# Cross-attention with two dense layers on eight cores: second-layer weights loaded and cast at other steps

## The chip, the cores and the metric

One Trainium2 chip; the kernel runs on all 8 of its cores as one program, each core with its own rows of the input. The metric is the device time of the slowest core in microseconds (us), as the median of several executions.

## The reference, cut to what matters

Batch 4, 256 rows of width 256 each. First a gated 16-head cross-attention (heads of 16), then a block of two cross-attention layers over the same context, each with 16 heads of width 128, and at the end two dense layers, 256 to 1024 and back:

```
x = hidden + tanh(gate) * attention16(hidden, layer_norm(ctx)) @ Wo.T
for l in (1, 2):
    h = layer_norm_l(x)
    x = x + softmax(q(h) @ k(ctx).T / sqrt(128)) @ v(ctx) @ wo_l + bo_l
h = layer_norm_mlp(x)
out = x + gelu(h @ w_fc1 + b_fc1) @ w_fc2 + b_fc2
```

Each of q, k and v is 256 to 2048; k and v have one extra position, a bias.

## The kernel before, in words

Each core has 128 query rows of one batch entry and that entry's whole context of 256 rows. Values are kept in 32 bits; where a product needs the precision, both factors are split into a rounded high part (`...H`) and the rest (`...L`), and TensorE makes three products (`three_passes`, L264 to L268). A weight's high part is a cast, its low part a subtraction on GpSimd (POOL).

The program is written out by hand, engine by engine, with semaphores between them; each engine takes its instructions in the order written. There are 8 pairs of heads per layer, and one **step** per pair: steps 0 to 7 are the first layer, 8 to 15 the second. In a step `p` of the second layer

- TensorE (PE) makes the scores of pair p (`scores`, L579), transposes the probabilities of pair p-1 (L515), fills in a projection of keys or values for a later step (`STEP_FILL`, L94 to L97), projects the queries of pair p+2 (L445), makes the output product of pair p-2 (`output`, L612) and the values product of pair p-1 (L607). The scores of pair p wait until the exponentials of pair p-1 have been read out of the same bank (`s_exp`, L584); the transposes wait for the normalised probabilities (`s_norm`, L509); the output product waits for the low parts of the attended values (`a_lo`, L622) and of the output weights (`wo_lo`, L623).
- ScalarE (ACT) makes the exponentials (L748), which wait for the maxima, and the high parts.
- VectorE (DVE) takes, in this order: the low parts of pair p-2 (`values_lo`, aL, L939, from step 10), the maxima of pair p (nb, L899), the low part of the queries of p+1 (qL, L931), then, once the exponentials are there, the reciprocal (rs, L903) and the normalisation (pr, L906), the cast of the step's half of the output weights (woH, L946), the step's fill (v, L915, or kL, L922), and in steps 10 to 13 one quarter of the cast of the second dense layer's weights (w2H, L1051).
- POOL takes the low part of the step's half of the output weights (woL, L1122), in step 8 the sum of the residual rows (xb, L1156), the step's low part of key or value weights (wkL, wvL, L1113, by `SPLITS`, in steps 8 to 11 one half each), and in steps 10 to 13 the low part of the quarter of w2 that DVE has cast in that step (w2L, L1161).

SyncE (SP) issues the loads in one list, sorted by the number of a step, and each load waits until its buffer is free. The output weights of a step have one half of one buffer: step p's load waits for the low part of step p-2 (L349, L350). Before, the load of w2 (1 MB) stands at step 5 and that of w1 (1 MB) at step 7, where it is behind a load of query weights.

Of the kernel before, what the change touches and what calls it, by code (L numbers as in the profile page):

```python
# [47 lines left out]
QUADS = LAYERS * HEADS // QUAD  # L48
# [4 lines left out]
LP = HEADS // 2  # L53
# [8 lines left out]
KSLOTS = 5  # L62
PT_SLOTS = 4
WSLOTS = 2
W2_AT, W2_PARTS = 10, 4


C_LN = 0
# [64 lines left out]
def build_program(nc, x_rows, x_t, ctx_rows, ctx_t, mask_rows, cols, ident_in, w0q, w0k, w0v, w0o,  # L133
                  wv, wk, wq, wo, bv_rows, out_rows, w1, w2, out):
    with ExitStack() as ctx:
# [151 lines left out]
        def split_count(n, halves):  # L287

            return n // WSLOTS * 2 + halves
# [25 lines left out]
        @block.sync  # L315
        def _(sp):
            def load_wv(n):
                if n >= 2:
                    sp.wait_ge(wv_hi[(n - 2) % WSLOTS], split_count(n - 2, 2))
                    sp.wait_ge(wv_lo[(n - 2) % WSLOTS], split_count(n - 2, 2))  # L320
                sp.dma_start(wv_raw[:, n % 2, :], wv[n]).then_inc(d_wv[n % 2], 16)

            def load_wk(n):
                if n >= 2:
                    sp.wait_ge(wk_hi[(n - 2) % WSLOTS], split_count(n - 2, 2))
                    sp.wait_ge(wk_lo[(n - 2) % WSLOTS], split_count(n - 2, 2))
                sp.dma_start(wk_raw[:, n % 2, :], wk[n]).then_inc(d_wk[n % 2], 16)

            def load_wk_pair(n, h):
                sp.dma_start(weight_half(K, quad_view(wk_raw[:, n, :]), h),  # L330
                             weight_half(K, quad_view(wk[n]), h)).then_inc(d_wk_pair[n][h], 16)

            def load_beta(n):
                if n >= BSLOTS:
                    sp.wait_ge(v_add, TT * (n - BSLOTS) + TT)
                if n == 0:
                    sp.wait_ge(d_rows_out, 16)
                src = beta_rows[0, n]
                sp.dma_start(beta[:, n % BSLOTS, :], bass.AP(tensor=src.tensor, offset=src.offset, ap=[
                    [QUADS * QW, BCOPIES], [0, P // BCOPIES], [1, QW]])).then_inc(d_beta[n % BSLOTS], 16)  # L340

            def load_wq(n):
                if n >= 2:
                    sp.wait_ge(q_mm, 2 * (n - 2) + 2)
                sp.dma_start(wq_raw[:, n % 2, :], wq[n]).then_inc(d_wq[n % 2], 16)

            def load_wo(n, h):
                if n >= 1:
                    sp.wait_ge(wo_hi, 2 * n + h - 1)  # L349
                    sp.wait_ge(wo_lo, 2 * n + h - 1)  # L350
                sp.dma_start(half(wo_raw, h), half(wo[n], h)).then_inc(d_wo[h], 16)


            def load_rows():
                sp.dma_start(flat(rows_b[:, :, :]), bass.AP(tensor=out_rows.tensor, offset=out_rows.offset,
                                                            ap=[[0, P], [1, (LAYERS + 1) * HID]])).then_inc(d_rows, 16)

            def load_w1():
                sp.wait_ge(x_add, 1)
                sp.dma_start(flat(w1_s[:, :, :]), w1).then_inc(d_w1, 16)  # L360

            def load_w2():
                sp.wait_ge(x_add, 1)
                sp.dma_start(flat(w2_s[:, :, :]), w2).then_inc(d_w2, 16)

            sp.dma_start(flat(c_rows[:, :, :]), ctx_rows).then_inc(d_crows, 16)
            sp.dma_start(x[:, :], x_rows).then_inc(d_x, 16)
            sp.dma_start(prm[:, :], cols).then_inc(d_prm, 16)
            sp.dma_start(flat(w0q_s[:, :, :]), w0q).then_inc(d_w0q, 16)
            sp.dma_start(flat(w0k_s[:, :, :]), w0k).then_inc(d_w0k, 16)  # L370
            sp.dma_start(flat(w0v_s[:, :, :]), w0v).then_inc(d_w0v, 16)
            load_wk_pair(0, 0)
            load_wk_pair(0, 1)
            sp.wait_ge(beta_done, 1)
            sp.dma_start(bass.AP(tensor=beta_rows.tensor, offset=beta_rows.offset, ap=[
                [BW, BPARTS], [QUADS * QW, BCOPIES], [1, BW]]),
                beta_s[:, :].unsqueeze(1).to_broadcast([BPARTS, BCOPIES, BW])).then_inc(d_rows_out, 16)
            load_wk_pair(1, 0)
            load_wk_pair(1, 1)
            load_wv(0)  # L380
            load_beta(0)
            load_wv(1)
            sp.dma_start(flat(w0o_s[:, :, :]), w0o).then_inc(d_w0o, 16)
            load_beta(1)

            done_at = {item[:2]: step for step in sorted(SPLITS) for item in SPLITS[step]}
            later = [(2 * (n - 1) + h, load_wo, n, h) for n in range(1, QUADS) for h in range(2)]
            for n in range(2, QUADS):
                later += [(done_at[V, n - 2], load_wv, n), (BETA_AT[n], load_beta, n),
                          (done_at[K, n - 2], load_wk, n), (2 * (n - 2) - 1, load_wq, n)]  # L390
            later += [(-8, load_wq, 0), (-6, load_wq, 1), (-5, load_wo, 0, 0), (-5, load_wo, 0, 1)]
            later += [(5, load_w2), (7, load_w1), (-4.5, load_rows)]
            for step, load, *quad in sorted(later, key=lambda entry: entry[0]):
                load(*quad)
            sp.wait_ge(f2_add, 1)
            sp.dma_start(out, res[:, :]).then_inc(d_out, 16)
            sp.wait_ge(d_out, 16)
# [479 lines left out]
        def _(dve):  # L877
# [140 lines left out]
            for l in range(LAYERS):  # L1018
                first, last = l * LP, (l + 1) * LP - 1
                if l == 0:  # L1020
                    dve.wait_ge(o0_mm, 1)
                    dve.scalar_tensor_tensor(x[:, :], o_ps[:, 0:HID], prm[:, C_GATE:C_GATE + 1], x[:, :],
                                             ALU.mult, ALU.add).then_inc(x_add, 1)
                else:
                    dve.wait_ge(o_mm, l * LP)
                    dve.wait_ge(xb_add, l)
                    dve.tensor_tensor(x[:, :], o_ps[:, 0:HID], xb[:, :], ALU.add).then_inc(x_add, 1)
                dve.wait_ge(x_add, l + 1)
                norm_stats([x[:, :]], TT + l)
                norm_root(l + 1, 1)  # L1030
                norm_scale(l + 1, [x[:, :]], [xn[:, :]])
                fill_lo(END_FILL[l]["output"] + END_FILL[l]["norm"])
                query_lo(first)
                fill_lo(END_FILL[l]["queries"])
                for p in range(first, min(last + 2, PAIRS - 2)):
                    if first + 2 <= p < last:
                        values_lo(p - 2)
                    if p <= last:
                        maxima(p)
                    if p < last:  # L1040
                        query_lo(p + 1)
                    if last <= p <= last + 1:
                        values_lo(p - 2)
                    if p <= last:
                        normalise(G0 + p)
                        split_wo_hi(p // 2, p % 2)
                    fill_lo(STEP_FILL[p] if p <= last else END_FILL[l + 1]["transposes"])
                    if W2_AT <= p < W2_AT + W2_PARTS:
                        i = p - W2_AT
                        dve.wait_ge(d_w2, 16)  # L1050
                        dve.tensor_copy(w2_part(w2H, i), w2_part(w2_s, i)).then_inc(w2_hi, 1)  # L1051
                    if p == last + 1:
                        values_lo(p - 1)
                        fill_lo(END_FILL[l + 1]["values"])

            p = PAIRS - 1
# [40 lines left out]
        def _(pool):  # L1097
# [52 lines left out]
            for l in range(LAYERS):  # L1150
                for p in range(l * LP, (l + 1) * LP):
                    if p < PAIRS - 1:
                        split_wo_lo(p // 2, p % 2)
                    if p % LP == 0:
                        pool.wait_ge(x_add, l + 1)
                        pool.tensor_tensor(xb[:, :], x[:, :], rows_b[:, l, :], ALU.add).then_inc(xb_add, 1)  # L1156
                    splits_lo(p)
                    if W2_AT <= p < W2_AT + W2_PARTS:
                        i = p - W2_AT
                        pool.wait_ge(w2_hi, i + 1)  # L1160
                        pool.tensor_tensor(w2_part(w2L, i), w2_part(w2_s, i), as_f32(w2_part(w2H, i)),  # L1161
                                           ALU.subtract).then_inc(w2_lo, 1)
                    if p % 2 == 1 and p // 2 + KSLOTS < QUADS:
                        key_bias(p // 2 + KSLOTS)
# [69 lines left out]
```

## Time and profile before

| what | us |
|---|---|
| median of 3 runs | 151.32 (151.19 to 151.44) |
| the profiled execution, its own time | 150.23 |
| its span, slowest core (core 6) | 148.4 |
| the other cores' spans | 146.7 to 148.2 |

The profiled execution's time is its slowest core's span and 1.8 us around it. The granted clock of TensorE was 1.00 on all cores. In the rows further on, a start is in us from the start of the span, L is a line of the kernel, and what stands in brackets is how long the engine had been idle and what released it. A line with x2 or more is several instructions in one.

### The profile page before, as it was taken

Reading aid. Unit: us, or ns where it says so; the run is one execution under the profiler, and the core shown is the slowest. Engines: PE = TensorE matmul, PEld = TensorE weight load, DVE = VectorE, ACT = ScalarE, POOL = GpSimd, SP = SyncE. Lnnn points to the kernel's source line nnn. Section 1 sums busy time; section 2 is a strip of 40 time slices with the busy share of each in tenths; the row PEclk is TensorE's granted clock in tenths of the full one; section 3 lists DMA queues with packets and bytes.
Section 4 is the critical chain, followed back from the end, with each engine's and each line's share of the span. In section 5 each row is a group of like instructions: output and inputs, shape, how many; then the busy total and the mean of one; then the engine's idle time right before and its main releaser. Section 6 shows DMA issues by size and latency. Waiting matters only on the chain.

```text
span 148.4 us, 3289 instructions; the slowest of 8 cores (146.7 to 148.4 us)
## 1 busy us (share of the span) xinstructions
PE 141.5 (95%) x1084; PEld 128.2 (86%) x1084; DVE 102.7 (69%) x325; ACT 102.4 (69%) x276; POOL 72.4 (49%) x81
## 2 busy tenths in 40 slices
PE   6889999999999999999999999999999997999992
PEld 5787987777787999999899899999899996979992
DVE  0628758887666588867898757468888889943571
ACT  4448879977997568779967665757887765636550
POOL 3046785483693015666999920004869946300000
PEclk9999999999999999999999999999999999999999
DMA  4898998679996088387955973009753221000001
GB/s 116 171 284 203 226 294 242 253 213 332 189 321 211 4 157 199 96 242 213 298 187 151 316 231 116 4 0 351 202 175 131 71 71 47 28 0 0 4 0 35
DMA packets 9745, 23.69 MB, mean 160 GB/s; under 512 B 1088, under 2 KB 2816, under 8 KB 9472
## 3 DMA queue, kind: packets, MB, share of 16 engines
q1 hardware_dynamic: 9504, 23.41, 54.5%
q8 instruction: 9, 0.15, 0.4%
q10 hardware_dynamic: 224, 0.07, 0.2%
q14 instruction: 8, 0.07, 0.2%
HBM read 23.21 MB, written 0.26 MB: 158 GB/s over the span
## 4 chain that ended last, share of the span: by engine, by line
PE 56%; DVE 20%; issue 9%; ACT 8%; DMA 4%; SPq 1%; ACTq 0%; DVEq 0%
PE ring L445 7%; PE ring L266 6%; ACT pr L748 6%; PE ring L268 6%; PE ring L267 6%; PE a_ps L607 6%; DVE pr L906 5%; PE pt_ps L515 4%; DMA w0q_s<-w0q 4%; PE ring L691 3%; DVE nb L899 3%; DVE s L978 2%; PE o_ps L266 2%; PE o_ps L268 2%; PE o_ps L267 2%
## 5 line engine op out<-in xcount | busy, mean ns | idle before, releaser
L1122 POOL TENSOR_TENSOR woL<-wo_raw,woH 128x512 fp32r<-128x512 f32 x15 | 19.5, 1303 | 37.5 <-DVE woH L946 37.5
L1113 POOL TENSOR_TENSOR wvL<-wv_raw,wvH 128x512 fp32r<-128x512 f32 x16 | 20.4, 1285 | 6.2 <-ACT wvH L738 6.2
L1113 POOL TENSOR_TENSOR wkL<-wk_raw,wkH 128x512 fp32r<-128x512 f32 x16 | 20.3, 1288 | 4.6 <-ACT wkH L738 4.6
L906 DVE TENSOR_SCALAR_CACHE_REDUCE pr<-pr,rs 128x256 f32<-128x256 f32 x48 | 21.1, 477 | 0.8
L748 ACT ACTIVATE pr<-sc,nb 128x257 f32<-128x257 f32 x32 | 14.9, 475 | 6.1 <-DVE nb L899 5.8
L266 PE MATMUL ring<-ctxH,wkH 128*128 128x256 f32 x64 | 19.1, 299 | 0.0
L756 ACT ACTIVATE pt<-pt_ps 128x512 f32<-128x512 f32 x24 | 14.2, 592 | 5.4 <-PE pt_ps L515 5.4
L268 PE MATMUL ring<-ctxH,wkL 128*128 128x256 f32 x64 | 17.8, 279 | 0.0
L267 PE MATMUL ring<-ctxL,wkH 128*128 128x256 f32 x64 | 17.8, 278 | 0.0
L445 PE MATMUL ring<-hT,wq_raw 128*128 128x128 f32 x128 | 16.9, 275 | 0.0
L607 PE MATMUL a_ps<-pt,v 128*128 128x128 f32 x120 | 16.0, 276 | 0.8 <-DVE aL L939 0.8
L922 DVE SCALAR_TENSOR_TENSOR kL<-ring,kH 128x512 fp32r<-128x512 f32 x16 | 11.0, 688 | 8.2 <-ACT kH L763 8.2
L445 PEld LDWEIGHTS ring<-hT,wq_raw 128*128 128x128 f32 x128 | 15.8, 191 | 0.3
L607 PEld LDWEIGHTS a_ps<-pt,v 128*128 128x128 f32 x120 | 14.6, 191 | 1.4 <-issue 1.4
L515 PE MATMUL pt_ps<-ident,pr 128*128 128x128 f32 x96 | 15.1, 279 | 0.7 <-DVE pr L906 0.2
L783 ACT ACTIVATE aH<-a_ps,prm 128x128 fp32r<-128x128 f32 x30 | 9.4, 366 | 7.0 <-PE a_ps L607 6.9
L266 PE MATMUL ring<-wvH,ctxH 128*128 128x512 f32 x32 | 13.8, 431 | 0.0
L515 PEld LDWEIGHTS pt_ps<-ident,pr 128*128 128x128 f32 x96 | 10.6, 141 | 3.5 <-DVE pr L906 2.7
L903 DVE RECIPROCAL rs<-sm 128x2 f32<-128x2 f32 x24 | 4.0, 166 | 13.0 <-ACT pr L748 12.9
L267 PE MATMUL ring<-wvL,ctxH 128*128 128x512 f32 x32 | 12.6, 395 | 0.0
L268 PE MATMUL ring<-wvH,ctxL 128*128 128x512 f32 x32 | 12.6, 395 | 0.0
L266 PEld LDWEIGHTS ring<-ctxH,wkH 128*128 128x128 f32 x64 | 12.0, 188 | 0.2
(132 smaller groups left out, 377.6 us busy)
## 6 DMA issues: line engine op xcount, KB each, us to landing
wv_raw<-wv SPq DMA_DIRECT2D x8, 512.0 KB, 7.7
wq_raw<-wq SPq DMA_DIRECT2D x8, 512.0 KB, 6.5
wo_raw<-wo SPq DMA_DIRECT2D x16, 256.0 KB, 4.7
wk_raw<-wk SPq DMA_DIRECT2D x6, 512.0 KB, 7.6
beta<-beta_rows SPq DMA_DIRECT2D x8, 256.0 KB
w_s<-w SPq DMA_DIRECT2D x2, 1024.0 KB, 8.7
wk_raw<-wk SPq DMA_DIRECT2D x4, 256.0 KB, 6.8
w0o_s<-w0o SPq DMA_DIRECT2D x1, 512.0 KB, 11.0
```

Of the source, the lines that this page charges most:

```text
L266: pe.matmul(dst, lhs[0], rhs[0], start=first, stop=False)
L267: pe.matmul(dst, lhs[0], rhs[1], start=False, stop=False)
L268: return pe.matmul(dst, lhs[1], rhs[0], start=False, stop=last)
L445: mm = pe.matmul(dst[:, h * P:(h + 1) * P], wq_raw[:, n % 2, c:c + HD], hT[:, kt, :], start=kt == 0, stop=kt == KT - 1)
L515: mm = pe.transpose(pt_ps[:, c:c + P], pr[:, s % 2, h, tt * P:(tt + 1) * P], ident[:, :])
L607: mm = pe.matmul(heads_bank(p, h), v[:, n % VSLOTS, tt, hh * HD:(hh + 1) * HD], pt[:, (G0 + p) % PT_SLOTS, (h * TT + tt) * P:(h * TT + tt ...
L748: e = act.activation(pr[:, s % 2, h, 0:width], src[:, h, 0:width], ACT.Exp, bias=nb[:, s % 2, h:h + 1], scale=scale, accum_out=sm[:, s % 2 ...
L756: act.activation(pt[:, s % PT_SLOTS, :], pt_ps[:, :], ACT.Copy).then_inc(pt_cp, 1)
L906: t = dve.tensor_scalar(pr[:, s % 2, h, 0:SEQ], pr[:, s % 2, h, 0:SEQ], rs[:, s % 2, h:h + 1], None, ALU.mult, ALU.add, accum_out=told[:, ...
L922: dve.scalar_tensor_tensor(kL[:, n % KSLOTS, hh:hh + 2, 0:SEQ], ring_bank((K, p))[:, :].rearrange("p (h t) -> p h t", h=2), SCALE, as_f32( ...
L1113: pool.tensor_tensor(weight_half(kind, lo[:, n % WSLOTS], h), weight_half(kind, quad_view(raw[:, n % 2, :]), h), as_f32(weight_half(kind, ...
L1122: pool.tensor_tensor(half(flat(woL[:, n % 2]), h), half(wo_raw[:, :], h), as_f32(half(flat(woH[:, n % 2]), h)), ALU.subtract).then_inc(wo_ ...
```

## The change

The loads of w2 and w1 move behind the load of step 7's output weights in the list (the load that fills the buffer's half which step 7 has left, and that step 9 casts), and that load moves from 7 to 6.4 in the list. w1 then stands ahead of the query weights behind which it stood. The four casts of w2 on DVE move from steps 10, 11, 12 and 13 to steps 8 (two), 9 and 12, behind the fill of their step as before; the four subtractions on POOL move with them, behind the splits of their step.

```
-W2_AT, W2_PARTS = 10, 4
+W2_PARTS = 4
+W2_SPLITS = {8: [0, 1], 9: [2], 12: [3]}
...
-            later = [(2 * (n - 1) + h, load_wo, n, h) for n in range(1, QUADS) for h in range(2)]
+            later = [(min(2 * (n - 1) + h, 6.4) if 2 * (n - 1) + h == LP - 1 else 2 * (n - 1) + h, load_wo, n, h) for n in range(1, QUADS) for h in range(2)]
...
-            later += [(5, load_w2), (7, load_w1), (-4.5, load_rows)]
+            later += [(6.5, load_w2), (6.6, load_w1), (-4.5, load_rows)]
...
-                    if W2_AT <= p < W2_AT + W2_PARTS:
-                        i = p - W2_AT
+                    for i in W2_SPLITS.get(p, []) if p <= last else []:
                         dve.wait_ge(d_w2, 16)
                         dve.tensor_copy(w2_part(w2H, i), w2_part(w2_s, i)).then_inc(w2_hi, 1)
...
-                    if W2_AT <= p < W2_AT + W2_PARTS:
-                        i = p - W2_AT
+                    for i in W2_SPLITS.get(p, []):
                         pool.wait_ge(w2_hi, i + 1)
                         pool.tensor_tensor(w2_part(w2L, i), w2_part(w2_s, i), as_f32(w2_part(w2H, i)),
                                            ALU.subtract).then_inc(w2_lo, 1)
```

## Rows read from the trace of the kernel before

**Rows 1.** The page, part 1: busy time, share of the span, instructions.
```profile
PE 141.5 (95%) x1084; PEld 128.2 (86%) x1084; DVE 102.7 (69%) x325; ACT 102.4 (69%) x276; POOL 72.4 (49%) x81
```
**Rows 2.** Waits of PE from 92 us on: us in total, times, longest us.
```profile
PE a_ps L607 <- DVE aL L939: 0.8, 1, 0.8
PE pt_ps L515 <- DVE pr L906: 0.2, 1, 0.2
```
**Rows 3.** Timeline of DVE, steps 8 to 10: start us, us, what.
```profile
101.95 0.69 DVE L915 TENSOR_TENSOR v<-ring,beta 128x512 f32<-128x512 f32 x1
102.55 0.68 DVE L899 TENSOR_REDUCE nb<-sc 128x2 f32<-128x514 f32 x1
...
104.32 0.17 DVE L903 RECIPROCAL rs<-sm 128x2 f32<-128x2 f32 x1 [0.57 <-ACT pr L748]
...
105.33 0.42 DVE L946 CAST woH<-wo_raw 128x512 fp32r<-128x512 f32 x1
105.67 0.60 DVE L939 SCALAR_TENSOR_TENSOR aL<-a_ps,prm,aH 128x128 fp32r<-128x128 f32 x2
106.19 0.68 DVE L899 TENSOR_REDUCE nb<-sc 128x2 f32<-128x514 f32 x1
```
**Rows 4.** Timeline of PE and its weight loads, steps 10 to 15.
```profile
104.34 0.19 PEld L266 LDWEIGHTS sc<-kH,qH 128*128 128x128 f32 x1 [0.28 <-ACT pr L748]
...
105.47 0.66 PE L515 MATMUL pt_ps<-ident,pr 128*128 128x128 f32 x4
...
108.38 0.37 PE L266 MATMUL sc<-kH,qH 128*128 128x258 f32 x1
...
113.07 0.66 PE L515 MATMUL pt_ps<-ident,pr 128*128 128x128 f32 x4
...
122.44 0.37 PE L266 MATMUL sc<-kH,qH 128*128 128x258 f32 x1
...
126.05 1.13 PE L607 MATMUL a_ps<-pt,v 128*128 128x128 f32 x8 [0.80 <-DVE aL L939]
```
**Rows 5.** Timeline of POOL, steps 8 and 9.
```profile
102.11 1.27 POOL L1122 TENSOR_TENSOR woL<-wo_raw,woH 128x512 fp32r<-128x512 f32 x1 [15.86 <-DVE woH L946]
103.35 0.73 POOL L1156 TENSOR_TENSOR xb<-x,rows_b 128x256 f32<-128x256 f32 x1
104.03 1.28 POOL L1113 TENSOR_TENSOR wkL<-wk_raw,wkH 128x512 fp32r<-128x512 f32 x1
```
**Rows 6.** Groups of POOL from 98 to 131 us: busy us, mean ns.
```profile
L1161 POOL TENSOR_TENSOR w2L<-w_s,w2H 128x512 fp32r<-128x512 f32 x4 | 5.1, 1276 | 0.7 <-DVE w2H L1051 0.7
```
**Rows 7.** Timelines of DVE and POOL where a cast meets a POOL instruction.
```profile
118.39 1.12 DVE L1051 CAST w2H<-w_s 128x512 fp32r<-128x512 f32 x1
...
117.94 1.28 POOL L1122 TENSOR_TENSOR woL<-wo_raw,woH 128x512 fp32r<-128x512 f32 x1 [0.36 <-DVE woH L946]
...
71.45 0.77 DVE L946 CAST woH<-wo_raw 128x512 fp32r<-128x512 f32 x1
...
61.57 0.20 POOL L1103 TENSOR_SCALAR kL<-kbL 128x8 fp32r<-128x8 f32 x1
...
69.42 2.52 POOL L1113 TENSOR_TENSOR wvL<-wv_raw,wvH 128x512 fp32r<-128x512 f32 x2
71.91 0.37 POOL L1103 TENSOR_SCALAR kH<-kbH 128x8 fp32r<-128x8 f32 x1
```
**Rows 8.** Timeline of the DMA issues on SP (SPq).
```profile
78.75 0.42 SPq L364 DMA_DIRECT2D w_s<-w  x1
...
86.35 0.33 SPq L351 DMA_DIRECT2D wo_raw<-wo  x1
...
98.47 0.43 SPq L360 DMA_DIRECT2D w_s<-w  x1
```
**Rows 9.** The loads of w2 and w1: from issue to landing.
```profile
DMA to landing us min/median/max: 6.7/8.7/10.8
```
**Rows 10.** Step 11's load of output weights, issued 107.2: from issue to landing.
```profile
DMA to landing us min/median/max: 5.5/5.5/5.5
```

## The prediction

> **What bounds the kernel now.** I read the busy shares first: PE is busy for 95% of the span, VectorE and ScalarE for 69%, POOL for 49% [rows 1]. Read alone, that says that only PE's own work counts. But a queued matmul counts as busy too, so I then read PE's waits in the second layer, where the change lies: two are booked, 0.8 us on the low parts aL and 0.2 us on the probabilities [rows 2]. Last, the timelines of steps 8 to 10 show how near VectorE stands behind PE. From one maxima to the next, 102.55 to 106.19, it takes 3.64 us [rows 3]: 1.77 us until the reciprocal (maxima, the exponentials on ScalarE), 1.01 us for reciprocal and normalisation until the cast of the output weights, 0.34 us for that cast and 0.52 us for aL. PE is tied in twice: the scores of pair 10 start at 104.34, released by the exponentials of pair 9 [rows 4], 1.79 us behind the maxima of pair 9, and the transposes of pair 9 at 105.47 [rows 4], 0.14 us behind the moment at which the cast is due. So in steps 8 and 9 VectorE has no lead over PE: what is put into its loop there comes out in PE's starts.
>
> **What a cast costs.** Alone, a cast of this size takes 0.42 us, and the next VectorE instruction starts 0.34 us behind its start [rows 3]. Beside POOL it is another matter. The cast of w2 at 118.39 met POOL's subtraction of 117.94 to 119.22 and ended at 119.51, after 1.12 us: 0.29 us behind POOL's end [rows 7]. The one at 71.45 met POOL's pair that ended at 71.94 and ended at 72.22, 0.28 us behind, although POOL had its next instruction ready; that one took 0.37 us where its like takes 0.20 [rows 7]. So a cast waits for the POOL instruction under way, gets in before the next, and delays that one by some 0.15 us. The Trainium skill (SBUF — State Buffer, "Who interferes with whom") has this as a rule: a copy in a two-port mode and a GpSimd instruction want one port pair, the first to start holds it for its whole length, and the other blocks. By the rule with a full cast of 0.42 us behind POOL's end, each of the three collisions that I count on the path below would cost 0.13 us more and the sum would be 0.4 us higher; I take the 0.29 us of the rows.
>
> **The change part by part.**
> *The loads.* w2 leaves SP's list at 78.75 and is issued behind the load of 86.35; w1 leaves 98.47 and follows w2, some 12 us earlier than now [rows 8]. At the slower of the two landings seen, 10.8 us [rows 9], w2 is there at about 98, and its first cast is due at 102.55, so the wait on it costs nothing; the cover is 4.5 us. The loads that w2 and w1 were ahead of only get freer queues. No engine waits for a load in this stretch now [rows 2, 3], so I book no gain and no loss. The other moves in the list change no order that matters: each of those loads is released by POOL or PE.
>
> *Step 8, two casts in.* They come due behind the v addition, at 102.55 [rows 3]. POOL is then in woL, 102.11 to 103.38 [rows 5]. The first cast ends at 103.67. POOL's next, xb, was ready and takes the ports: 0.73 us, delayed by 0.15, ends at about 104.25 [rows 5, 7]. The second cast ends at 104.54, and the maxima of pair 9 start 0.08 us ahead of that, at 104.45 instead of 102.55: **+1.9 us**. Lower bound: the second goes straight behind the first, 0.34 us, and the maxima start at 103.95, +1.4. Upper bound: POOL's wkL, 1.28 us [rows 5], goes ahead too, +3.1. I take the row at 71.45, one POOL instruction per wait. The scores of pair 10 follow at 104.45 + 1.79 = 106.24, +1.9 as well; PE stands idle for it, its order is fixed.
>
> *Step 9, one cast in.* The cast of the output weights is due at 104.45 + 2.78 = 107.23. POOL now has no pause: wkL to about 105.6, then the two subtractions of w2 that moved here, 1.28 us each [rows 6], to 106.9 and 108.1. So this cast, which ran freely at 105.33 [rows 3], now ends at 108.4. The moved cast runs freely behind it, since POOL's next waits for the first (0.34, to 108.7), then aL, 0.52. The maxima of pair 10 start at 109.2 instead of 106.19: **+3.0**. So 1.1 us are added here, 0.75 of them by the collision. Bounds: 0.34 (no collision) and 1.3 (a whole POOL instruction in the way).
>
> *Steps 10 and 11, two casts out.* The output weights' cast of step 10 is due at 109.2 + 2.78 = 112.0. POOL does woL from 108.6, wkL and the third w2L, 3.8 us, to 112.4; the cast ends at 112.66, and after aL the maxima of pair 11 start at 113.1. The transposes of pair 11 follow 2.78 + 0.14 later, at 116.0; now they start at 113.07 [rows 4]: +2.95. The cast that left step 10 thus saves almost nothing: a longer wait for POOL stands in its place. The cast that left step 11 saves nothing either: behind the transposes of 113.07 PE has key projections and runs without a pause up to the scores at 122.44 [rows 2, 4], so they move by +2.95 as one block, to 125.4. Step 11's output weights are loaded later, as they wait for the low part of step 9, now done at about 109.9; with 5.5 us to landing [rows 10] they come at about 115.8, as their cast is due. If they are 1 us late, PE's key projection covers it.
>
> *Steps 12 and 13, one cast moved from 13.* The last cast in step 12 meets woL again, like the 118.39 one, so step 12 stays as it is. Step 13 has none, aL of pair 12 is done at about 127.6, and PE reaches its values product 2.8 us behind the scores (126.05 less the 0.80 wait, less 122.44 [rows 4]), at 128.2. The 0.8 us wait [rows 2] is gone: **-0.8**. The tail behind it is unchanged.
>
> **Sum.** 1.9 + 1.1 - 0.05 - 0.8 = +2.15, say +2.2 us. The profiled execution took 150.23 us around its span of 148.4; it would be 152.4. The median of the runs, 151.32, lies 1.09 us above the profiled one, and I carry that over: **153.5 us**. With the ends taken singly (step 9 without the collision: +1.4; step 8 with a second POOL instruction in the way, +1.2 more: +3.4) this case's own range is 152.7 to 154.7.
>
> **The rivals.**
> *A, no collision in step 8.* If both casts get in ahead of woL or beside it, they cost 0.68 us, step 9's 0.34 falls into the lead of 0.4 us that VectorE's loop has there (the scores of pair 11 start at 108.38 [rows 4], the exponentials of pair 10 allow 106.19 + 1.79), and the wait of 0.8 goes: about 0, 151.3 us. It decides where the casts come due before 102.11. Against it: they stand behind the v addition of 0.60 us [rows 3], 0.44 us too late.
> *B, the casts hide and only the relief is left: faster.* It decides if VectorE's extra time before the maxima of pair 9 is under some 0.8 us, the wait that is given back in step 13; were the casts free altogether, the 0.8 us would go and at most the other 0.2 us booked [rows 2]: -1.0, 150.3 us. For it: VectorE is 69% busy and idles 0.57 us in step 9 [rows 1, 3]. Against it: that idle time lies inside the loop, between maxima and reciprocal, and the casts stand ahead of the maxima.
> *C, POOL wins twice.* The second cast of step 8 waits for xb and for wkL: 1.3 us more, of which step 9's collision gives little back: +3.4, 154.7 us. Against it: the row at 71.45.
> That the loads come too late for the casts is excluded but for a landing twice as slow as any seen.
>
> **How the numbers follow.** Forecast 0.75; A 0.08; B 0.10; C 0.07. Within 0.2% (0.3 us, about what a measurement of this kernel can tell from no change) is A: 0.08. Faster is B: 0.10. Slower is the forecast with C: 0.82. The range leaves out A and B, 0.18, and reaches from a little under the forecast's low end to a little over C: 152.4 to 155.0.
>
> **What would show it.** In the profile after: two casts of w2 in step 8 of about 1.1 and 0.9 us, the first ending 0.29 us behind woL; a wait of some 2 us of PE or its weight loads for the exponentials ahead of the scores of pair 10; casts of output weights in steps 9 and 10 that are longer than 0.42 us; POOL without a pause from 102 to 108; no wait on aL in step 14; the scores of pair 14 at about 125.4. It is wrong if the casts of step 8 take 0.42 us, or if the maxima of pair 9 come before 103.5 us, or if the delay of pair 10 has shrunk by more than 1 us at the scores of pair 14.

## The result, and the profile after

The changed kernel took 152.81 us (median of 20 runs, beside 151.25 us for 20 runs of the kernel before). The ratio is 1.0092, with a 95% interval of 1.0064 to 1.0119: the change costs 1.4 us, between 1.0 and 1.8. In some of these runs, and in most on the chips of the experiments, some cores have a mean clock of about 0.83 and the time is 13 to 15 us longer, so ratios leave such runs out, and further on kernels are also compared by the **median core**, the median span of all cores that are not among them. The profiled execution took 152.38 us, 2.15 us above that of before.

PE's waits of the slowest core from 90 us on (us in total, times, longest us):

```profile
PE sc L267 <- ACT pr L749: 2.0, 1, 2.0
PE pt_ps L516 <- DVE pr L907: 0.2, 1, 0.2
```

The wait on aL [rows 2] is gone; a wait of 2.0 us for the exponentials ahead of the scores of pair 10 has come. VectorE's timeline on that core (start us, us, what; its maxima of pair 8 start at 98.84, before at 98.82, so starts can be compared as they stand):

```profile
101.97 0.68 DVE L916 TENSOR_TENSOR v<-ring,beta 128x512 f32<-128x512 f32 x1
102.57 1.99 DVE L1051 CAST w2H<-w_s 128x512 fp32r<-128x512 f32 x2
104.48 0.68 DVE L900 TENSOR_REDUCE nb<-sc 128x2 f32<-128x514 f32 x1
...
107.25 1.18 DVE L947 CAST woH<-wo_raw 128x512 fp32r<-128x512 f32 x1
108.35 0.42 DVE L1051 CAST w2H<-w_s 128x512 fp32r<-128x512 f32 x1
108.69 0.60 DVE L940 SCALAR_TENSOR_TENSOR aL<-a_ps,prm,aH 128x128 fp32r<-128x128 f32 x2
109.21 0.68 DVE L900 TENSOR_REDUCE nb<-sc 128x2 f32<-128x514 f32 x1
```

and POOL's:

```profile
102.13 1.27 POOL L1122 TENSOR_TENSOR woL<-wo_raw,woH 128x512 fp32r<-128x512 f32 x1 [15.60 <-DVE woH L947]
103.36 0.91 POOL L1156 TENSOR_TENSOR xb<-x,rows_b 128x256 f32<-128x256 f32 x1
104.23 1.44 POOL L1113 TENSOR_TENSOR wkL<-wk_raw,wkH 128x512 fp32r<-128x512 f32 x1
105.64 2.51 POOL L1160 TENSOR_TENSOR w2L<-w_s,w2H 128x512 fp32r<-128x512 f32 x2
108.51 1.39 POOL L1122 TENSOR_TENSOR woL<-wo_raw,woH 128x512 fp32r<-128x512 f32 x1 [0.36 <-DVE woH L947]
```

Read them side by side. The two casts take 1.99 us together (1.12 and 0.95 us one by one) where two free ones would take 0.76 (0.34 and 0.42 [rows 3]): they end at 104.56, behind woL and xb. xb takes 0.91 us where it took 0.73 [rows 5]. The maxima of pair 9 start at 104.48 against 102.55 [rows 3], 1.9 us later. The output weights' cast of step 9 starts inside the two subtractions that the change put there, 105.64 to 108.15, and ends at 108.43, 0.28 us behind them; it was free at 105.33 [rows 3]. The maxima of pair 10 start 3.0 us later than before.

The clock shows something that none of these steps holds. On core 0 of the same execution (stretch, its length, busy us and instructions of PE, PEld, DVE, ACT, POOL, then the granted clock, DMA share and GB/s):

```profile
104.00:106.00 2.00, 1.01 (x7) 0.81 (x7) 1.39 (x7) 2.00 (x9) 2.00 (x3) 1.00 0.54 180
106.00:108.00 2.00, 2.00 (x13) 1.97 (x13) 2.00 (x5) 0.94 (x2) 1.63 (x2) 0.67 0.07 19
108.00:110.00 2.00, 2.00 (x10) 2.00 (x10) 1.39 (x5) 1.49 (x6) 2.00 (x3) 0.50 0.18 46
110.00:112.00 2.00, 2.00 (x19) 2.00 (x19) 1.77 (x8) 1.23 (x5) 1.64 (x2) 0.98 0.93 339
```

and on core 7:

```profile
108.00:110.00 2.00, 1.60 (x14) 1.41 (x14) 2.00 (x7) 0.77 (x2) 1.77 (x2) 1.00 0.14 47
```

Behind the 2.0 us wait, core 0's TensorE ran at 0.50, its lower level of 1.2 GHz, for a while; core 7 had the same wait and kept 1.00. Five of the eight cores fell, three did not. The stretch from the maxima of pair 8 to those of pair 15 takes 29.13 us on the profiled core before, 30.99 to 31.00 us after on the three cores that kept their clock, and 31.02 to 31.33 us on the five that did not.

### The profile page after: what moved, and what is told of

Read it like the earlier page. It is cut to its first block, busy times and chain, and to the rows that moved or that the text cites. A ratio compares the mean times of both kernels' runs of the same rounds, so it can differ in the third digit from the quotient of the medians.

```text
span 150.6 us, 3289 instructions; the slowest of 8 cores (149.1 to 150.6 us)
## 1 busy us (share of the span) xinstructions
PE 142.1 (94%) x1084; PEld 128.4 (85%) x1084; DVE 103.8 (69%) x325; ACT 102.6 (68%) x276; POOL 72.5 (48%) x81
## 4 chain that ended last, share of the span: by engine, by line
PE 42%; DMA 20%; DVE 17%; ACT 9%; issue 6%; POOL 2%; SPq 1%; ACTq 0%; DVEq 0%
DMA wv_raw<-wv 7%; ACT pr L749 6%; DMA wo_raw<-wo 5%; PE ring L446 5%; PE a_ps L608 5%; DMA wk_raw<-wk 4%; PE ring L267 4%; PE ring L268 4%; PE ring L269 4%; DVE pr L907 4%; DVE nb L900 3%; DMA bv_s<-bv_rows 3%; PE pt_ps L516 3%; PE ring L692 2%; PE o_ps L267 2%
## 5 line engine op out<-in xcount | busy, mean ns | idle before, releaser
L446 PE MATMUL ring<-hT,wq_raw 128*128 128x128 f32 x128 | 17.6, 282 | 0.0
L446 PEld LDWEIGHTS ring<-hT,wq_raw 128*128 128x128 f32 x128 | 16.3, 197 | 0.3
L608 PEld LDWEIGHTS a_ps<-pt,v 128*128 128x128 f32 x120 | 15.1, 196 | 0.4 <-issue 0.2
L267 PE MATMUL sc<-kH,qH 128*128 128x258 f32 x32 | 10.4, 325 | 2.0 <-ACT pr L749 2.0
```

The lines of the kernel that those rows point to most:

```text
L267: pe.matmul(dst, lhs[0], rhs[0], start=first, stop=False)
L446: mm = pe.matmul(dst[:, h * P:(h + 1) * P], wq_raw[:, n % 2, c:c + HD], hT[:, kt, :], start=kt == 0, stop=kt == KT - 1)
L608: mm = pe.matmul(heads_bank(p, h), v[:, n % VSLOTS, tt, hh * HD:(hh + 1) * HD], pt[:, (G0 + p) % PT_SLOTS, (h * TT + tt) * P:(h * TT + tt ...
```

## The experiments

The theory: a cast on VectorE waits for the POOL instruction under way, so what the change costs is set by what the casts of steps 8 and 9 meet on POOL, not by the casts themselves. The rivals: the moved loads; the amount of VectorE's work in these steps, wherever it stands; the lowered clock. The measures are the median core, against the kernel before on the same chip (147.70 to 147.80 us), and the stretch from the maxima of pair 8 to those of pair 15, on one core at full clock where nothing else is said (29.13 us before). The median core of the changed kernel differs by 0.3 us between two chips, so a difference of that size says little.

| kernel | median core, us | against before, us | stretch, us |
|---|---|---|---|
| the change again, two chips | 149.70; 149.40 | +2.0; +1.7 | 30.99 |
| loads only | 147.90 | +0.2 | 29.13 |
| casts only | 149.60 | +1.9 | 30.98 (clock lowered behind PE's wait) |
| subtractions back in steps 10 to 13 | 149.20 | +1.5 | 30.09 |
| casts of step 8 ahead of the reciprocal | 149.10 | +1.35 | 30.47 |
| both of these | 146.80 | -0.9 | 28.20 |
| casts between the layers, twice | 146.35; 146.35 | -1.4; -1.35 | 27.75 |
| 18 products in the wait | 149.55 | +1.8 | 31.05 |
| 9 products in the wait | 149.40 | +1.6 | 31.00 |

**The change once more**, no edit.

> The changed kernel once more, as the measure for the others. Collision theory (casts and cast-blocked steps 8 and 9 on VectorE, each waiting for the POOL instruction under way): +2.2 us against the kernel before, as between the two profiled executions (152.38 less 150.23). If the smaller difference of the medians is the true one: +1.4 us. The cores' own spans are to tell the two apart: by the collision theory most cores lie about 2.2 us above their spans of before, not only the slowest.

> The changed kernel on the same chip as the two others: median core about 2.0 us above the kernel before, as on the first chip.

Its median core lies 2.0 and 1.7 us above the kernel before, on two chips. On the second chip the ratio of the device times was 1.0157 (1.0046 to 1.0268), which holds both the first result and the forecast's 1.0144. So the loss is on the typical core, not only on the slowest one.

**The parts alone.** For the first the casts were left in steps 10 to 13, for the second the loads where they were (each against the kernel before; the lines left out are those of the change):

```
...
-            later += [(5, load_w2), (7, load_w1), (-4.5, load_rows)]
+            later += [(6.5, load_w2), (6.6, load_w1), (-4.5, load_rows)]
```

```
-W2_AT, W2_PARTS = 10, 4
+W2_PARTS = 4
+W2_SPLITS = {8: [0, 1], 9: [2], 12: [3]}
...
```

> Only the loads of w2 and w1 are moved, the casts stay in steps 10 to 13. Collision theory: 0, within 0.3 us of the kernel before, since no engine waits for a load in either trace. Rival, the moved loads cost the time by crowding the queues at 87 to 95 us or by coming late: then most of the +1.4 to +2.2 us shows here, and a wait on a DMA appears.

> Only the casts and their subtractions are moved; the loads stay where they were, with w2 issued at about 78.8 us. Collision theory: the same time as the changed kernel, +1.4 to +2.2 us, with two casts of together about 2.0 us in step 8. Rival, the loads: about 0.

The loads alone: +0.2 us by the median core, a stretch of 29.11 to 29.14 us on seven cores, and the old wait of PE:

```profile
PE a_ps L607 <- DVE aL L939: 0.8, 1, 0.8
```

On core 7, the slowest of that execution, the sign of the rival did appear. VectorE waited there for the load of step 11's output weights, and the stretch took 29.81 us:

```profile
114.04 0.43 DVE L946 CAST woH<-wo_raw 128x512 fp32r<-128x512 f32 x1 [0.85 <-DMA wo_raw<-wo]
```

One core of the version with the casts between the layers, whose loads are in their old places, waits 0.47 us for the same load, so no run shows that the moved loads made it late; no core of the changed kernel's three profiled executions waits for a load in this stretch. The casts alone have the whole loss, +1.9 us, with two casts of together 1.99 us in step 8 and, on the two cores of the profiled execution with a mean clock of 0.989, a stretch of 30.98 and 30.99 us. The loads are out as the cause of the loss on the typical core.

**Step 9's collision taken out.** POOL's subtractions go back to their old steps:

```
+W2_LOWS = {10: [0], 11: [1], 12: [2], 13: [3]}
...
-                    for i in W2_SPLITS.get(p, []):
+                    for i in W2_LOWS.get(p, []):
                         pool.wait_ge(w2_hi, i + 1)
```

> The changed kernel with POOL's four subtractions of w2 put back to steps 10, 11, 12 and 13; the casts stay in steps 8, 8, 9 and 12. Step 8's collision (with the low part of the output weights and with the residual sum) stays, step 9's goes, as POOL then has a pause when the output weights' cast of step 9 is due. Collision theory: that cast takes 0.42 us and not 1.18, the maxima of pair 10 come at about 108.4 and not 109.2, and the time is about 0.8 to 1.0 us under the changed kernel's. Rival, the amount of work on VectorE alone counts: no gain, as the same four casts stand in the same places.

VectorE's timeline on a core at full clock, whose maxima of pair 8 start at 98.07:

```profile
106.48 0.42 DVE L948 CAST woH<-wo_raw 128x512 fp32r<-128x512 f32 x1
106.81 0.42 DVE L1052 CAST w2H<-w_s 128x512 fp32r<-128x512 f32 x1
107.15 0.60 DVE L941 SCALAR_TENSOR_TENSOR aL<-a_ps,prm,aH 128x128 fp32r<-128x128 f32 x2
107.67 0.68 DVE L901 TENSOR_REDUCE nb<-sc 128x2 f32<-128x514 f32 x1
```

The cast takes 0.42 us again, and the maxima of pair 10 come 9.60 us behind those of pair 8, where the changed kernel has 10.37: 0.77 us, as the collision theory had it, with the same four casts in the same places. The stretch falls from 30.99 to 30.09 on this core. The median core shows only 0.5 us of that. About half of the cores had a clock that fell behind PE's wait, and here that costs: in the profiled execution the three cores with a mean clock of 0.989 needed 30.91 to 31.26 us for the stretch. On one of them the queries' projection behind the wait took 1.89 us, where the core at full clock needed 1.06.

**Step 8's collision taken out.** Its two casts stand ahead of the reciprocal, the rest as in the change:

```
+                    for i in W2_SPLITS[p] if p == LP and l == 1 else []:
+                        cast_w2(i)
                     if p <= last:
                         normalise(G0 + p)
                         split_wo_hi(p // 2, p % 2)
...
-                    for i in W2_SPLITS.get(p, []) if p <= last else []:
+                    for i in W2_SPLITS.get(p, []) if LP < p <= last else []:
```

The edit takes more than the collision out of the loop: the casts now stand where VectorE waits anyway, so their own 0.68 us goes too.

> The changed kernel with the two casts of step 8 put ahead of the step's reciprocal, where VectorE waits 0.57 us for the exponentials and POOL is idle (it starts at 102.1 us); the rest is as in the changed kernel. Collision theory: the two casts take 0.42 us each and cost together about 0.1 us, so the maxima of pair 9 come at about 102.6 and not 104.5; step 9's collision stays. Time about 1.6 us under the changed kernel's, some +0.6 us against the kernel before. Rival, the amount of work on VectorE in step 8: the pair costs 0.68 us wherever it stands, and the time is 1.2 us under the changed kernel's at most, with the maxima of pair 9 at 103.2 or later.

The first half came out: two casts in 0.75 us, and the maxima of pair 9 3.73 us behind those of pair 8, as before. The second half did not: 1.35 us above the kernel before, not 0.6. VectorE and POOL on a core at full clock (maxima of pair 8 at 98.27):

```profile
99.39 0.75 DVE L951 CAST w2H<-w_s 128x512 fp32r<-128x512 f32 x2
...
102.00 0.68 DVE L900 TENSOR_REDUCE nb<-sc 128x2 f32<-128x514 f32 x1
...
104.78 1.50 DVE L947 CAST woH<-wo_raw 128x512 fp32r<-128x512 f32 x1
106.20 1.48 DVE L951 CAST w2H<-w_s 128x512 fp32r<-128x512 f32 x1
```

```profile
103.47 1.29 POOL L1118 TENSOR_TENSOR wkL<-wk_raw,wkH 128x512 fp32r<-128x512 f32 x1
104.72 2.68 POOL L1165 TENSOR_TENSOR w2L<-w_s,w2H 128x512 fp32r<-128x512 f32 x2
```

Step 9's cast now comes due 0.06 us behind the start of the first subtraction and waits for all of it; the next cast finds the second one ahead of it and waits for all of that. Step 9's price grew from 1.1 to 2.5 us (its two maxima lie 6.12 us apart, 3.64 before). My expectation had carried step 9's cost over as a constant; it is a matter of when the cast falls due within POOL's instruction. In the device time, the slowest core's, nothing was gained: the ratio is 1.0166 (1.0094 to 1.0238), beside the changed kernel's 1.0157 on that chip. As in the last version, a fallen clock costs here: three cores of the profiled execution needed 31.33 to 31.41 us for the stretch, the five at full clock 30.47 to 30.50.

**Both taken out.** The last two edits together.

> Both edits together: step 8's two casts ahead of the reciprocal and POOL's subtractions of w2 back in steps 10 to 13; casts of the third and fourth quarter in steps 9 and 12 as in the changed kernel. Collision theory: no cast of steps 8 to 10 is longer than 0.42 us, the maxima of pair 10 come at about 106.5 counted as in the changed kernel's trace, that is 2.7 us earlier, PE has no wait of 2 us, and the median core lies about 0.5 to 0.8 us under the kernel before and 2.5 us under the changed kernel. Rival, the number of casts in steps 8 and 9 counts and not what they meet: some 1 us above the kernel before.

VectorE on a core at full clock, whose maxima of pair 8 start at 98.30:

```profile
99.42 0.75 DVE L952 CAST w2H<-w_s 128x512 fp32r<-128x512 f32 x2
...
104.81 0.42 DVE L948 CAST woH<-wo_raw 128x512 fp32r<-128x512 f32 x1
105.14 0.42 DVE L952 CAST w2H<-w_s 128x512 fp32r<-128x512 f32 x1
...
106.00 0.68 DVE L901 TENSOR_REDUCE nb<-sc 128x2 f32<-128x514 f32 x1
```

The maxima of pair 10 come 7.70 us behind those of pair 8, 2.67 us sooner than in the changed kernel, and the stretch is 28.20 us. The median core is 0.9 us under the kernel before and 2.6 us under the changed kernel on that chip, the device ratio 0.9968 (0.9912 to 1.0024). Three casts still stand in steps 8 and 9, so the amount of work, wherever it stands, is out as the cause. The four kernels show how little the collisions add up: taking one out gains 0.9 us of the stretch (step 9's) or 0.5 (step 8's), taking both 2.8.

**The casts between the layers**, from the kernel before:

```
...
-                fill_lo(END_FILL[l]["output"] + END_FILL[l]["norm"])
+                for i, item in enumerate(END_FILL[l]["output"] + END_FILL[l]["norm"]):
+                    fill_lo([item])
+                    if l == 1 and i < 2:
+                        cast_w2(i)
                 query_lo(first)
+                if l == 1:
+                    cast_w2(2)
...
+                    if p == LP and l == 1:
+                        cast_w2(3)
                     if p <= last:
                         normalise(G0 + p)
...
```

The lines left out define `cast_w2`, take the casts out of steps 10 to 13, and put the four subtractions ahead of POOL's woL of step 8.

> From the kernel before, with its loads: the four casts put between the layers, behind the value addition and the first key fill that follow the layer norm (two), behind the first queries' low part (one), and ahead of step 8's reciprocal (one), with POOL's four subtractions ahead of step 8, where POOL has been idle from 86 to 102 us. VectorE has waits of 0.8 to 0.9 us there. Collision theory: all four are hidden, the casts of steps 10 to 13 are gone, the 0.8 us wait of PE on aL with them: 1.0 us under the kernel before, 150.3 us on its median. Rival, VectorE's loop is not what PE waits for and only the casts in step 8 hurt: no difference from the kernel before.

> The four casts between the layers once more, for its time against the kernel before: its median core lay 1.35 us lower in the first run of it, but only two of its runs were undisturbed on all cores. Collision theory: 1.0 to 1.4 us lower again, as nothing of the four casts is left in steps 9 to 13. Rival, the cores' spans of the first run were a matter of that chip: no difference.

1.4 and 1.35 us under the kernel before by the median core. In the device time the first run shows no gain (150.49 and 150.84 us, beside 149.76 to 151.85 for the kernel before); the slowest core of its profiled execution had waited 1.6 us for another load ahead of the stretch. The second run's ratio is 0.9926 (0.9874 to 0.9979), some 1.1 us faster. VectorE's timeline in the second run (the maxima of pair 8 start at 99.36):

```profile
93.49 0.42 DVE L951 CAST w2H<-w_s 128x512 fp32r<-128x512 f32 x1
94.36 0.69 DVE L923 SCALAR_TENSOR_TENSOR kL<-ring,kH 128x512 fp32r<-128x512 f32 x1 [0.46 <-ACT kH L764]
94.97 0.59 DVE L951 CAST w2H<-w_s 128x512 fp32r<-128x512 f32 x1
95.96 0.69 DVE L923 SCALAR_TENSOR_TENSOR kL<-ring,kH 128x512 fp32r<-128x512 f32 x1 [0.40 <-ACT kH L764]
```

Each cast is followed by an instruction that still waits for ScalarE, so it cost nothing; the one that met the end of a subtraction took only 0.59 us. The other two stand likewise: 0.45 and 0.24 us of waiting are left behind them. By the second run this version beats both kernels.

**The lowered clock.** Products of zeros on TensorE in the wait ahead of the scores of pair 10, 18 of them and then 9:

```
+                    if p == LP + 2:
+                        for _ in range(18):
+                            pe.matmul(o_ps[:, HID:HID + P], zero[:, :], zero[:, :], start=True, stop=True)
                     if p <= last:
                         scores(p)
```

> The changed kernel with 18 products of zeros on TensorE ahead of the scores of pair 10, written to an unused half bank, in the 2.0 us in which it waits for the exponentials of pair 9. In the changed kernel the granted clock fell to 0.5 for 2 to 4 us behind that wait on five of eight cores, and the scores of pair 11 came at 111.94 there where the rows at full clock allow 111.0. If the pause is what lowered the clock, and the lower clock costs: the clock is 1.00 on all cores and the time 0.3 to 0.5 us under the changed kernel's, the rest of the loss staying. Rival, the lower clock lies in VectorE's shadow and costs nothing: the clock is 1.00 and the time the same.

> The changed kernel with 9 products of zeros ahead of the scores of pair 10 in place of 18: those 18 were 36 matmuls in the trace and took 4.1 us, past the end of the wait; 9 are to fill its 2.0 us. If the lower clock behind the wait costs time: clock 1.00 on nearly all cores, and the stretch from the maxima of pair 8 to those of pair 15 takes 31.0 us on them, as on the changed kernel's cores at full clock, and not the 31.15 to 31.33 of its cores at lower clock; the median core is 0.1 to 0.2 us under the changed kernel's. Rival, the products themselves cost as much: 31.05 or more and no gain in the spans, as with 18.

The clock stayed up in both, with a mean of at least 0.995 on 40 of 42 and 36 of 40 cores counted, against 67 of 152 in the changed kernel. The 18 products filled more than the wait. PE on a core at full clock, first with 18 products, then with 9:

```profile
103.26 4.18 PE L645 MATMUL o_ps<-zero 128*128 128x128 f32 x36
107.20 0.36 PE L267 MATMUL sc<-kH,qH 128*128 128x258 f32 x1
```

```profile
104.31 2.17 PE L645 MATMUL o_ps<-zero 128*128 128x128 f32 x18
106.47 0.39 PE L267 MATMUL sc<-kH,qH 128*128 128x258 f32 x1
```

With 9 products every core of the profiled execution needed 30.99 to 31.02 us for the stretch, as the changed kernel's cores at full clock do: the lowered clock cost up to 0.34 us on the cores that had it. The median core of that run lies 0.3 us under the changed kernel's on the first chip and level with it on the second, so in the device time no gain can be told: the ratios are 1.0124 (1.0032 to 1.0215) with 18 products and 1.0153 (1.0066 to 1.0240) with 9. Most of the loss stays when the clock does. The run with 18 tells one thing more: there the scores of pair 10 start 9.20 us behind the maxima of pair 8 and not 7.43, and the stretch is 31.05 us all the same. PE had 1.7 us to spare at that point.

## Why the prediction was right, and where it was off

*The direction and the place.* The forecast was slower, by what the casts meet in steps 8 and 9; the chip gave slower, and the experiments put the loss there. Counted from the maxima of pair 8, the forecast's marks were met to 0.05 us: the maxima of pair 9 at 5.64 (forecast 5.63), those of pair 10 at 10.37 (10.38). The first cast of the pair waits for woL and the second for xb, one POOL instruction each, and step 9's cast of output weights for w2L, as forecast. On a core that kept its clock the scores of pair 14, counted likewise, come 2.91 us later than before, forecast 2.95.

*The term that was mis-sized: what step 13 gives back.* The prediction took -0.8 us, PE's booked wait on aL. On core 7, at full clock, whose maxima of pair 8 start at 98.57, PE's rows are

```profile
125.10 0.37 PE L267 MATMUL sc<-kH,qH 128*128 128x258 f32 x1
...
127.75 1.05 PE L608 MATMUL a_ps<-pt,v 128*128 128x128 f32 x8
```

The delay falls from 2.91 us at the scores of pair 14 to 1.95 at the values product behind them: -0.96 us. From those scores to that product PE needs 2.65 us without a wait, and before it needed 3.61; the prediction had subtracted the booked 0.80 from that and got 2.8. So the booked wait is 0.16 us short of what its going gave back. The profile models the ends of matmuls, which would explain it; no run shows that. With the 0.1 us that the tail gives back too, the stretch grows by 1.86 us on a core at full clock, not by 2.15.

*What was not in the sum: the clock.* It fell behind PE's wait on five of the profiled cores and added 0.03 to 0.34 us to the stretch there. The profiled slowest core had 31.32 us, +2.19: that this meets the forecast's +2.15, and the profiled time the forecast's 152.4, is two misses of opposite sign, so it is luck.

*From the core to the median.* The prediction carried the difference of two executions over to the medians whole, with 1.09 us from the profiled execution to the median: 153.5 against 152.81 measured. The profiled execution came out as forecast, so the miss of 0.7 us lies in that carry: after, the median stands 0.43 us above the profiled execution. By the ratio the change costs 1.4 us (1.0 to 1.8), on the typical core 1.7 to 2.0. One part of that difference can be counted: over 20 runs of the kernel before, the slowest core lies on average 1.2 us above the median of its eight, over 19 of the changed kernel 1.0 us. What is left is within the ratio's interval.

*A link that was too tight.* The prediction passed the 1.9 us on through the scores of pair 10 as well as through VectorE's loop. The run with 18 products shows that the scores had 1.7 us of room: at that point the loss runs through VectorE's maxima, and PE's wait of 2.0 us is mostly a sign of it.

*A cover that was not tried.* The prediction held that a load of step 11's output weights which comes 1 us late is covered by PE's key projection. In the changed kernel it was not late. In the loads-only version, with the casts in their old steps, core 7 waited 0.85 us for it and 0.68 us of that was still there at the maxima of pair 15, so there it was not covered.

*The rivals.* That the casts of step 8 get in free is refuted by 1.99 us for the two; that they hide, by the maxima at 104.48; that POOL wins twice, by the second cast's end at 104.56, while wkL ended at 105.67. The Trainium skill (SBUF — State Buffer, "Who interferes with whom") says that the later of a two-port copy and a GpSimd instruction blocks until the first is done. The trace agrees on who waits; the cast ended 0.28 us behind the subtractions (108.43 against 108.15) where a full cast of 0.42 us behind them was the other reading.

## What to carry to other kernels

Price an instruction by what it stands beside, not by its free duration: here four casts of 0.34 us each, moved, cost 1.9 us in one place and gained 1.4 in another, against where they stood before, and the difference was whether POOL was busy and whether the next instruction had to wait anyway. When work is moved on two engines at once, follow both queues: the subtractions that went along on POOL hit an instruction that had not been moved. A collision's price depends on the phase, so take out all collisions of a loop before judging one of them.

## What the runs showed of the hardware that was not expected

- POOL and VectorE took turns: behind woL came the first cast, then xb, which was 0.18 us longer than before (0.91 against 0.73), then the second cast, then wkL, 0.16 us longer (1.44 against 1.28 [rows 5]).
- A cast that had to wait for a POOL instruction ended 0.28 to 0.30 us behind that instruction's end, whatever part of it was left: 108.43 behind 108.15 and 112.66 behind 112.37 in the changed kernel, 107.68 behind 107.40 in the version with step 8's casts ahead of the reciprocal.
- A 2.0 us wait of TensorE was followed by the lower clock on five cores and not on three of the same execution, so the wait by itself does not decide it. What the fallen clock cost differed from version to version: up to 0.34 us in the changed kernel, 0.8 to 1.2 us in the two versions with one collision taken out.
- A product of 128x128 zeros in 32 bits is two matmuls in the trace: 18 products are 36 and took 4.18 us.
